# A program of its own for the last graph's attention, with some heads' scores unstacked and the last steps on VectorE

## What was changed

The last body gets its own program on SyncE, TensorE, ScalarE and VectorE. The older graph's last value products and their transposes move ahead of the x1 transposes, with 8 and 28 filler products behind them. Heads 0, 1, 2, 3, 8 and 9 compute scores from `qk` directly, with three accumulated products of 32 rows for each half; the other six are stacked as before, with the store of the older graph between. Scores use three banks of their own and transposes two of the shared ones. The copies of transposed heads alternate between VectorE and ScalarE. VectorE does the last third of the residual add and the last normalisation, and the store is split in two by rows.

```diff
+LAST_ON_VECTOR = tuple(range(0, HEADS, 2))
+DIRECT = (0, 1, 2, 3, 8, 9)
...
+        def last_scores(h):
+            return psum[:, RING_BANK + h % 3, :]
+        def last_transposed(h):
+            return psum[:, h % 2, :]
...
+            def stack_head(h, g):
+                c, slot = divmod(h, HPC)
+                sp.wait_ge(sig["qk_filled"], count("qk_filled", g, (0, 0, HPC)[c]))
+                waits_apart(sp)
+                sp.wait_ge(sig["qk_lo"], count("qk_lo", g, c + 1))
+                for block, pair in enumerate((slice(1, 3), slice(1, 4, 2), slice(0, 3, 2))):
+                    sp.dma_start(qk_stack[block * HD:block * HD + HD, c % 2, slot, :, :].bitcast(F32),
+                                 qk[slot * HD:slot * HD + HD, c, pair, :].bitcast(F32)).then_inc(sig[f"stacked{h}"], 16)
...
+            def store_rows(i, g):
+                sp.wait_ge(sig["out_ready"], count("out_ready", g, i + 1))
+                sp.dma_start(out[g][i * P:(i + 1) * P, :], o[:, i, :]).then_inc(sig["out_stored"], 16)
...
+                if not gnn:
+                    stack_head(4, t)
+                    stack_head(5, t)
+                    store(t - 1)
+                    for h in (6, 7, 10, 11):
+                        stack_head(h, t)
+                    return
...
-            store(B - 1)
-            sp.wait_ge(sig["out_stored"], 16 * B)
+            store_rows(0, B - 1)
+            store_rows(1, B - 1)
...
+                def free_last_scores(h):
+                    if h < 3:
+                        wait_ring_free("qk", h, t)
+                    else:
+                        pe.wait_ge(sig["max_done"], count("max_done", t, h - 2))
+                def direct_scores(h):
+                    chunk, slot = divmod(h, HPC)
+                    rows = slice(slot * HD, slot * HD + HD)
+                    free_last_scores(h)
+                    pe.wait_ge(sig["qk_lo"], count("qk_lo", t, chunk + 1))
+                    for i in range(SC):
+                        for k, (q_part, k_part) in enumerate(((1, 2), (1, 3), (0, 2))):
+                            last = nc.tensor.matmul(last_scores(h)[:, i * S:(i + 1) * S],
+                                                    qk[rows, chunk, q_part, i * P:(i + 1) * P],
+                                                    qk[rows, chunk, k_part, :], start=k == 0, stop=k == 2)
+                    last.then_inc(sig["qk_filled"], 1)
+                def stacked_scores(h):
+                    chunk, slot = divmod(h, HPC)
+                    free_last_scores(h)
+                    pe.wait_ge(sig[f"stacked{h}"], count(f"stacked{h}", t, 16 * 3))
+                    for i in range(SC):
+                        last = nc.tensor.matmul(last_scores(h)[:, i * S:(i + 1) * S],
+                                                qk_stack[0:3 * HD, chunk % 2, slot, 0, i * P:(i + 1) * P],
+                                                qk_stack[0:3 * HD, chunk % 2, slot, 1, :], start=True, stop=True)
+                    last.then_inc(sig["qk_filled"], 1)
+                def scores_of(h):
+                    if h in DIRECT:
+                        direct_scores(h)
+                    else:
+                        stacked_scores(h)
+                def transpose_last(h):
+                    pe.wait_ge(sig["p_done"], count("p_done", t, h + 1))
+                    if h == 0:
+                        pe.wait_ge(sig["x1t_lo"], count("x1t_lo", t, 2))
+                    elif h == 1:
+                        pe.wait_ge(sig["qk_lo"], count("qk_lo", t, 2))
+                    else:
+                        name, k = pt_copied(h - 2, t)
+                        pe.wait_ge(sig[name], count(name, t, k))
+                    for k in range(SC):
+                        for i in range(SC):
+                            last = nc.tensor.transpose(last_transposed(h)[:, k * S + i * P:k * S + (i + 1) * P],
+                                                       probs[:, h % 3, i, k * P:(k + 1) * P], ident[:])
+                    last.then_inc(sig["pt_filled"], 1)
+                if not gnn:
+                    for h in range(HEADS - 3, HEADS):
+                        head_transpose(h, t - 1)
+                    head_values(1, t - 1)
+                    head_values(2, t - 1)
+                    wait_shared_free(pe, "x1t", 1, t, n, gat, gnn)
+                    keep_clock(8, 0)
+                    transpose_values(1, t - 1)
+                    transpose_values(2, t - 1)
+                    keep_clock(28, 0)
+                    transpose_x1(0)
+                    transpose_x1(1)
+                    transpose_x1(2)
+                    query_key(0)
+                    query_key(1)
+                    scores_of(0)
+                    scores_of(1)
+                    scores_of(2)
+                    values(0)
+                    transpose_last(0)
+                    scores_of(3)
+                    query_key(2)
+                    transpose_last(1)
+                    scores_of(4)
+                    values(1)
+                    transpose_last(2)
+                    scores_of(5)
+                    transpose_last(3)
+                    scores_of(6)
+                    head_values(0, t)
+                    transpose_last(4)
+                    scores_of(7)
+                    transpose_values(0, t)
+                    transpose_last(5)
+                    scores_of(8)
+                    transpose_last(6)
+                    scores_of(9)
+                    transpose_last(7)
+                    scores_of(10)
+                    head_values(1, t)
+                    transpose_last(8)
+                    scores_of(11)
+                    transpose_values(1, t)
+                    transpose_last(9)
+                    transpose_last(10)
+                    transpose_last(11)
+                    head_values(2, t)
+                    transpose_values(2, t)
+                    return
...
-            transpose_values(1, B - 1)
-            head_transpose(HEADS - 2, B - 1)
-            head_transpose(HEADS - 1, B - 1)
-            head_values(2, B - 1)
-            transpose_values(2, B - 1)
...
+                def copy_last(h):
+                    act.wait_ge(sig["pt_filled"], count("pt_filled", t, h + 1))
+                    act.wait_ge(sig["pvt_filled"], count("pvt_filled", t, slot_freed(h)))
+                    nc.scalar.activation(probs_t[:, h % PT_SLOTS, :, :].rearrange("p k s -> p (k s)"),
+                                         last_transposed(h), ACT.Copy).then_inc(sig["pt_act"], 1)
+                if not gnn:
+                    copy_values(1, t - 1)
+                    copy_values(2, t - 1)
+                    x1_transposed(0)
+                    x1_transposed(1)
+                    x1_transposed(2)
+                    query_key(0)
+                    query_key(1)
+                    heads(0, 1, 2, 3)
+                    query_key(2)
+                    copy_last(1)
+                    heads(4)
+                    copy_last(3)
+                    heads(5)
+                    copy_values(0, t)
+                    heads(6)
+                    copy_last(5)
+                    heads(7, 8)
+                    copy_last(7)
+                    heads(9)
+                    copy_values(1, t)
+                    heads(10)
+                    copy_last(9)
+                    heads(11)
+                    copy_last(11)
+                    copy_values(2, t)
+                    return
...
+                def add_last():
+                    dve.wait_ge(sig["pv_read"], count("pv_read", t, DC))
+                    dve.wait_ge(sig["x1_kept"], count("x1_kept", t, 1))
+                    cols = slice((DC - 1) * P, D)
+                    nc.vector.tensor_tensor(o[:, :, cols], o[:, :, cols], new_values[:, :, P:2 * P], ALU.add)\
+                        .then_inc(sig["z_ready"], 1)
+                def normalise_last():
+                    dve.wait_ge(sig["root2_ready"], count("root2_ready", t, 1))
+                    for i in range(SC):
+                        nc.vector.tensor_scalar(o[:, i, :], o[:, i, :], mv2[:, i, 0:1], root2[:, i:i + 1],
+                                                ALU.subtract, ALU.mult).then_inc(sig["out_ready"], 1)
+                def last():
+                    shift_rows()
+                    add_x()
+                    block_stats()
+                    sums_inverted(1, t - 1)
+                    sums_inverted(2, t - 1)
+                    normalise_x1()
+                    x1_transposed(0)
+                    x1_transposed(1)
+                    x1_transposed(2)
+                    read_values(1, t - 1)
+                    read_values(2, t - 1)
+                    query_key(0)
+                    head_max(0)
+                    query_key(1)
+                    head_max(1)
+                    head_max(2)
+                    out_stats(t - 1)
+                    values(0)
```

(78 more changed lines are left out.)

## What the kernel has to compute

```python
x1 = layernorm(y)
q, k, v = split(x1 @ Wq + bq), split(x1 @ Wk + bk), split(x1 @ Wv + bv)   # 12 heads of 32
scores = q @ k.T / sqrt(32) + beta * adj
scores = where(adj > 0, scores, -9e15)
probs = softmax(scores)
out = layernorm(x1 + probs @ v)
```

## The kernel as it stood

| | before |
|---|---|
| time, median of 3 runs | 1775.24 us (1773.95 to 1777.82) |
| profiled execution, its time and its span | 1775.53 us, span 1773.3 us |
| busy share of the span: TensorE, VectorE, ScalarE, GpSimd | 98%, 79%, 56%, 32% |
| TensorE busy and granted clock, 1690 to 1700 us | 10.00 of 10 us, 1.00 |
| the same, 1710 to 1720 us | 1.26 of 10 us, 0.57 |
| the same, 1720 to 1730 us | 10.00 of 10 us, 0.74 |
| the same, 1730 to 1740 us | 7.26 of 10 us, 0.94 |
| the same, 1740 to 1750 us | 8.05 of 10 us, 0.50 |
| the same, 1750 to 1760 us | 7.68 of 10 us, 0.88 |
| copy of a transposed head on ScalarE (128x512), mean | 0.59 us |

### One profiled run, no edit

The page is one execution under the profiler, slowest core; times in us unless marked ns, Lnnn a source line. Parts: engine busy times, 40 slices in busy tenths (PEclk is TensorE's granted clock), DMA queues, the critical chain, the costliest instruction groups (busy, mean ns, idle before and its releaser), DMA issues.

```text
span 1773.3 us, 45859 instructions
## 1 busy us (share of the span) xinstructions
PE 1732.5 (98%) x13338; PEld 1639.5 (92%) x13338; DVE 1394.4 (79%) x4365; ACT 997.4 (56%) x2860; POOL 575.2 (32%) x902
## 2 busy tenths in 40 slices
PE   7999999999999999999999999999999999999975
PEld 7999999999999999999999999999999999999964
DVE  4778778888778888778888778888778888778873
ACT  3366655566655566655566655565655565655554
POOL 2223324333324333324333324333324333334312
PEclk9999999999999999999999999999999999999987
DMA  5123232223232223332223332223232223332212
GB/s 181 40 67 93 77 86 61 71 72 92 77 86 60 71 72 92 77 85 60 72 73 92 77 83 62 71 74 92 77 80 63 72 74 92 77 78 66 72 47 72
DMA packets 132124, 136.75 MB, mean 77 GB/s; under 512 B 21632, under 2 KB 119680, under 8 KB 132096
## 3 DMA queue, kind: packets, MB, share of 16 engines
q1 hardware_dynamic: 132096, 136.41, 28.7%
HBM read 48.24 MB, written 12.58 MB: 34 GB/s over the span
## 4 chain that ended last, share of the span: by engine, by line
PE 93%; DVE 2%; SPq 1%; issue 1%; ACT 1%; POOL 1%; DMA 0%; POOLq 0%; DVEq 0%; ACTq 0%
PE psum L357 23%; PE psum L359 23%; PE psum L358 23%; PE psum L391 10%; PE psum L526 5%; PE psum L408 5%; SPq L294 1%; PE psum L494 1%; PE psum L417 1%; PE psum L483 1%; ACT probs_sb L711 0%; POOL act_lo_sb L1185 0%; PE psum L378 0%; DVE scores_sb L1046 0%; DMA xt_raw_sb<-xt 0%
## 5 line engine op out<-in xcount | busy, mean ns | idle before, releaser
L711 ACT ACTIVATE probs_sb<-scores_sb,neg_max_sb 128x256 f32<-128x256 f32 x768 | 381.9, 500 | 116.5 <-DVE neg_max_sb L1046 116.5
L1046 DVE CUSTOM_DVE_ANT_0 scores_sb<-psum,amask_sb 128x256 f32<-128x256 f32 x768 | 291.2, 419 | 121.0 <-PE psum L526 103.0
L357 PE MATMUL psum<-act_hi_sb,w_hi_sb 128*128 128x256 f32 x1152 | 335.5, 291 | 7.5 <-issue 4.9
L358 PE MATMUL psum<-act_lo_sb,w_hi_sb 128*128 128x256 f32 x1152 | 327.2, 284 | 0.0
L359 PE MATMUL psum<-act_hi_sb,w_lo_sb 128*128 128x256 f32 x1152 | 327.2, 284 | 0.0
L391 PE MATMUL psum<-ident_sb,probs_sb 128*128 128x128 f32 x1536 | 230.3, 278 | 5.8 <-ACT probs_sb L711 4.6
L357 PEld LDWEIGHTS psum<-act_hi_sb,w_hi_sb 128*128 128x128 f32 x1152 | 221.0, 192 | 8.8 <-issue 6.8
L358 PEld LDWEIGHTS psum<-act_lo_sb,w_hi_sb 128*128 128x128 f32 x1152 | 221.6, 192 | 0.0
L359 PEld LDWEIGHTS psum<-act_hi_sb,w_lo_sb 128*128 128x128 f32 x1152 | 221.4, 192 | 0.0
L391 PEld LDWEIGHTS psum<-ident_sb,probs_sb 128*128 128x128 f32 x1536 | 178.9, 141 | 25.9 <-ACT probs_sb L711 11.7
L700 ACT ACTIVATE qk_sb<-psum,bqk_col_sb 128x256 fp32r<-128x256 f32 x192 | 80.6, 471 | 207.3 <-PE psum L359 207.3
(11 more groups left out here) (111 smaller groups left out, 4415.4 us busy)
## 6 DMA issues: line engine op xcount, KB each, us to landing
qk_stack_sb<-qk_sb SPq DMA_DIRECT2D x1152, 64.0 KB, 2.0
xt_raw_sb<-xt SPq DMA_DIRECT2D x32, 384.0 KB, 3.4
x_rows_sb<-x SPq DMA_DIRECT2D x32, 384.0 KB, 3.1
out<-o_sb SPq DMA_DIRECT2D x32, 384.0 KB, 2.7
adj_rows_sb<-adj SPq DMA_DIRECT2D x32, 256.0 KB, 2.6
adjt_rows_sb<-adjt SPq DMA_DIRECT2D x32, 256.0 KB, 2.6
scores_sb<-w_gnn SPq DMA_DIRECT2D x2, 576.0 KB, 6.8
probs_sb<-w_gnn SPq DMA_DIRECT2D x2, 576.0 KB, 8.0
```

Of the source, the lines that this page charges most:

```text
L357: nc.tensor.matmul(dst, a_hi, b_hi, start=first, stop=False)
L358: nc.tensor.matmul(dst, a_hi, b_lo, start=False, stop=False)
L711: last = nc.scalar.activation(probs[:, k % 3, i, :], scores[:, k % 3, i, :], ACT.Exp, bias=neg_max[:, k, i:i + 1], scale=-1.0, accum_out=p ...
L1046: last = nc.vector.tensor_tensor_reduce(out=scores[:, h % 3, i, :], in0=ring("qk", h)[:, i * S:(i + 1) * S], in1=amask[:, i, :], scale=-1. ...
```

## On the chip

The edit hardly moved the run time (-0.21%).

The changed kernel takes 1772.51 us (median of 11 runs, 1771.62 to 1773.86) against 1776.34 us for the kernel before (median of 11). The ratio is 0.9979, with a 95% interval from 0.9971 to 0.9987. It is faster by 3.8 us, where 13.1 were forecast, and the time lies above the range of 1757 to 1768.

The account below looks back on a forecast made before the run. The prediction took the SyncE queue as the heads' limit before and ScalarE after; 9.5 us up to the last exponential (2.5 from the opening) plus 3.6 behind it made 13.1 off 1775.24, thus 1762 us, range 1757 to 1768.

Parts of the forecast that it names:

- The heads: From the first query and key product to the last exponential: fewer stacking copies shorten the SyncE queue, 7.0 us saved.
- ScalarE then becomes the limit: In the heads: ScalarE's exponentials (11.8 us), transposed copies (3.5) and value copies (about 1) replace the SyncE queue as limit.
- the 12 us of issue: SyncE queue in the heads: eighteen stacking copies remain, about 12 us of issue, with the older graph's store among them.
- The opening: Around the x1 transposes: query and key start some 3.4 us earlier, late transposes may cost 1.5; counted as 2.5.
- may push the x1 transposes late and give back about 1.5 us: Before the x1 transposes: 36 clock fillers take about 9 us at a low clock, which may cost about 1.5 us.
- The tail: Behind the last exponential: normalising on VectorE saves 2.3 us, the final add about 0.3, unqueued copies about 1; 3.6 together.
- the copies were to bring about 1: Behind the last exponential: copies of the last heads no longer queue together, about 1 us saved.
- The slower outcome that the prediction feared: TensorE at half clock from fillers to last head: fillers 6 us late, unstacked heads 1 us more each, near 1780; slower 0.02.

## Review

### Why the prediction was wrong

Main cause: of 13.1 us forecast, the heads were to bring 7.0 and brought 0.95, because two waits that cover each other held them. One is a chain of waits on TensorE, VectorE and ScalarE through the two value products, the other the stacking copies that stand in the SyncE queue behind the older graph's store. With the waits of the value products mended alone, the last exponential came 0.45 us earlier against the x1 transposes; with the older graph's store moved behind the copies of heads 6 and 7 alone, 0.03 us; with both, 4.85 us, and the kernel took 1764.82 us, 0.9939 of the kernel before (0.9925 to 0.9953), where the changed kernel takes 0.9979 (0.9971 to 0.9987). Of the 8.1 us between the spans of the profiled executions of these two kernels, 2.05 lie ahead of the x1 normalisation, where neither edit reaches.

**The heads: 7 us forecast, 0.95 measured, from the first query and key product to the last exponential.** The step that failed is "ScalarE then becomes the limit". I added up ScalarE's work, about 16.3 us, and the queue's issue time, and did not follow the fixed order of each engine from wait to wait. The work was about right, the limit was not: ScalarE was busy 16.7 of the 26.6 us from the first to the last exponential. The front did gain: the first exponential came 5.9 us sooner behind the first query and key product. Then the exponentials, 21.7 us from first to last before, took 26.6. The chain in the changed kernel is this. TensorE has the third query and key product between the two value products, and VectorE waits for the first value product by a count that is reached only when that third product is done, so it starts at 1737.68 us although the values were there by about 1734. The maximum of head 3 queues behind it, so ScalarE stands 3.52 us for head 3 and reads the third query and key product only afterwards, at 1740.55. VectorE then reads it, at 1741.40, and only that frees the bank for the second value product, for which TensorE had stood 4.01 us. The other wait lay just underneath: the store waits for GpSimd's normalisation of the older graph, which ends at 1740.54 us; it was issued at 1740.57, and the twelve copies behind it could not start before 1741.05. With the value chain mended TensorE stood 3.44 us for those copies instead. The prediction named the store in the queue and priced only the 12 us of issue.

The two waits are not all of the miss. With both mended the heads brought 5.8 of the 7.0 us, all of it at their front: the exponentials took 21.78 us from first to last, as before the change (21.67), with ScalarE busy for 16.7 of them. So ScalarE did not become the limit there either. Its longest wait between those exponentials was 1.62 us, for VectorE's maximum of head 3; what holds the rest is not shown.

The Trainium skill, "Trainium Architecture — The Big Picture", section "Inside one NeuronCore", says that the engines have instruction streams of their own and synchronise only through semaphores. The trace agrees: TensorE's 4.01 us end with VectorE's read of the query and key product.

**The opening: 2.5 us forecast, 0.4 lost.** The forecast's own terms, 3.4 us won by moving the value products and 1.5 given back by late x1 transposes, make 1.9 and not 2.5. Moving the value products ahead of x1 was priced right: from the x1 transposes to the first query and key product it is 1.40 us for 5.05, 3.65 saved where 3.4 were forecast, and with all fillers left out still 3.34. The fillers took 8.5 us for about 9, but that is luck. The prediction took them at a low clock, about 0.25 us each, near what one of the six transposes of x1 took there (1.54 us for six). In the changed kernel the granted clock was 1.00 from 1716 to 1724 us, and at that clock a filler took 0.229 us, a transpose 0.137 (0.82 for six): a higher clock and a dearer product cancelled. What failed is "may push the x1 transposes late and give back about 1.5 us". The fillers start only at 1716.07 us, behind the last value product, and x1 is ready at 1720.53: 8.5 us from there, with the value transposes between, cannot end before 1724. The transposes came 4.07 us later against x1. With 9 fillers for 28 in the second row that went away, the rest kept its length, and the kernel took 1768.84 us.

**The tail: 3.6 us forecast, 2.9 measured.** The normalisation on VectorE took 0.87 us for 3.28, 2.4 saved for 2.3. From the last exponential to the last value product it is 1.80 us for 2.46, 0.7 saved where the copies were to bring about 1. The last value product and its transposes ran at half clock, 1.94 and 0.69 us, where they had taken 1.07 and 0.44 before. That took back 1.1 us, and the sum had no term for it.

**The slower outcome that the prediction feared did not come about.** TensorE was not at half clock from the fillers to the last head: the granted clock was 1.00 from 1720 to 1740 us. It fell after the stall at the second value product, to 0.83 as a mean from 1740 to 1750 us.

Left open: fewer fillers, mended value waits and the later store in one kernel were not tried.

### What to carry to other kernels

When engines have fixed orders, the sum of each engine's work is only a floor: follow every wait to the instruction that releases it, and ask of a cumulative count which other product must finish before it is reached. A stall that stays when its releaser is taken away can be two stalls, as here, so take both away before a theory is dropped. Clock fillers belong in the time until the next work is ready, priced by their own row and from the moment they can start.

### What the runs showed of the hardware

A filler of 128 columns in f32 is two records in the trace and takes 0.229 us at a granted clock of 1.00 (6.42 us for 28). The Trainium skill, "FP8 and Floating Point Precision", section "TensorE Precision Notes", says that true f32 takes four passes through the array; an estimate from that page, four passes of 128 columns at 2.4 GHz, is 0.213 us, and the measured 0.229 agrees with it.

The rate of the last value product was not set by the wait right ahead of it. After 0.99 us of idle time, and 1.61 or 1.62 us in the wait before that, it took 1.94 us in the changed kernel, at a granted clock of 0.50, and 1.07 us, at 1.00, both with the two waits mended and with all fillers left out. With its transposes that is about 1.1 us, and the tail is 10.7 to 10.8 us in these two kernels and 11.8 to 12.0 in the changed kernel and the other variants.
